# First convolution in sixteen 32x32 tiles, read from raw units in place

### What is the reference?

```python
def _L0_conv_ref(x, w_experts, bias, fc_w, fc_b):
    pooled = x.mean(axis=(2, 3))
    routing = jax.nn.softmax(pooled @ fc_w.T + fc_b, axis=1)
    kernels = jnp.einsum('bn,noihw->boihw', routing, w_experts)
    xp = jnp.pad(x, ((0, 0), (0, 0), (1, 1), (1, 1)), mode='reflect')
    out = jax.vmap(conv_one)(xp, kernels)          # 3x3, one kernel per image
    return out + bias[None, :, None, None]
# L1, L2: 3x3 circular convolution, written with FFTs; L3: 5 taps down the diagonal
def _gn(v, G=8, eps=1e-5):                         # over channel pairs and all pixels
    ...
x = x + _L0_conv_ref(_gn(x), L0_conv_w_experts, L0_conv_bias, L0_conv_fc_w, L0_conv_fc_b)
x = x + _L1_conv_ref(_gn(x), L1_conv_weight)
x = x + _L2_conv_ref(_gn(x), L2_conv_weight)
x = x + _L3_conv_ref(_gn(x), L3_conv_filter_w)
```

### What was edited?

Layer 0 no longer reads shifted copies. A unit's 64 rows of contraction are split in two matmuls of 32 partitions: the output rows that lie across two units take two rows from unit `u` and two from unit `u + 1`, both in place. The weights for that get a third block (`swap`, four small VectorE copies per image). The two parts add up in the same PSUM bank; "upper" parts run on row groups 1 and 3, "lower" parts on row groups 0 and 2, four rounds (`LAG`) later, so that a round has 16 matmuls of 32x32. The number of rounds is 96 + 4 for the layer. Ring copies and capture of layer 0 are gone; all 16 raw units have slots of their own. Nine units are resident, three are loaded at the end of layer 3, four at the start of layer 0, and the seven reads for statistics move from layer 2 to layer 0 of the image before.

```diff
 HALVES = 2 * UNITS
 SLOTS = 25
-RAW_SLOTS = (16, 17, 18, 19, 8, 21, 15, 14, 13, 12, 16, 17, 18, 19, 20, 21)
-FIRST_SLOTS = (9, 10, 11, 9, 10, 11, 9, 10, 11, 9, 10, 11, 13, 14, 15)
+RAW_SLOTS = (21, 19, 16, 17, 18, *range(5, 16))
 PAD = 4
 WP = 518
 LEAN = 3
@@ -23,19 +22,24 @@
 EXPERTS = 3
 RING = 3
 RING_SLOTS = (16, 17, 18)
-CAPTURE_SLOTS = (23, 19, 20)
+CAPTURE_SLOTS = (None, 19, 20)
 STAGE_SLOTS = (22, 23, 24, 20)
 STAGES = len(STAGE_SLOTS)
-LATE = 10
-PEEKED = (10, 11, 12, 13, 14, 15, 4)
-PEEK_AT = (0, 1, 2, 6, 7, 8, 11)
+PEEKED = (5, 6, 7, 8, 9, 10, 11)
+PEEK_AT = (4, 5, 6, 8, 9, 10, 12)
 PEEKS = 3
-RESIDENT = (5, 3, 0, 1, 2, 6, 7, 8, 9)
+RESIDENT_FIRST = 5
+RESIDENT = (0, 1, 2, 3, 4, 15, 14, 13, 12)
+AT_END = (5, 6, 7)
+STREAMED = (8, 9, 10, 11)
+LAG = 4
+UPPER = 2
 BUFS = 4
 LAST = 3
 ROWS = 8
 SQUARE_COLS = TAPS * Q
 EXPERT_COLS = 3 * SQUARE_COLS
+FIRST_COLS = 3 * SQUARE_COLS
 TURNS = 3
...
-        CAPTURE_DMAS = ((2, 2), (1, 3), (2, 2))
+        CAPTURE_DMAS = ((0, 0), (1, 3), (2, 2))
...
-            def first_rows(following):
-            def first_capture(following):
...
+            def load_streamed(img, u):
                 pool.dma_start(slot_run(native(0, u)), dram_unit(x, img, u)).then_inc(raw_in[u], DMA)
...
             with pool.Fori(0, N_IMG) as img:
-                for layer in range(LAST):
-                    if layer > 0:
-                        inverse_root(layer_level(img, layer))
-                    if layer == 2:
-                        capture(img, 2)
+                for u in range(UNITS):
+                    if u < len(STREAMED):
+                        with pool.If(img > 0):
+                            load_streamed(img, STREAMED[u])
+                    if u + RESIDENT_FIRST < UNITS:
+                        reflect_raw(img, u + RESIDENT_FIRST)
+                    if u == PEEK_AT[0]:
                         with pool.If(img > 0):
                             for b in range(PEEKS):
                                 level = pool.to_reg(img * (out_uses(b) * DMA))
                                 pool.wait_ge(filled, 1)
                                 pool.wait_ge(x_out[b], level)
+                    if u in PEEK_AT:
+                        with pool.If(img < N_IMG - 1):
+                            peek_next(img, PEEK_AT.index(u))
+                    wrap_unit(img, 1, u)
+                    if u >= UNITS - RING:
+                        next_rows(img, 1, u - (UNITS - RING))
+                    if u == UNITS - 2:
+                        capture(img, 1)
+                with pool.If(img < N_IMG - 1):
+                    load_after(img, 0, 0, HALVES - 1)
+                for layer in range(1, LAST):
...
-                    for u in range(4):
+                    for u in range(RESIDENT_FIRST):
                         reflect_raw(img + 1, u)
                     level = pool.to_reg(img + 1)
                     pool.wait_ge(filled, 1)
                     pool.wait_ge(edge_conv, level)
-                    for u in (6, 7, 8, 9, 4):
-                        load_after(img, u, LAST, 2 * ORDER.index(native(0, u) - 1) + 1)
+                    for u in RESIDENT[RESIDENT_FIRST:]:
+                        load_after(img, u, LAST, 2 * ORDER.index(u - 1) + 1)
                 inverse_root(layer_level(img + 1, 0))
                 with pool.If(img < N_IMG - 1):
-                    first_rows(img + 1)
-                    for u in range(4, LATE):
-                        reflect_raw(img + 1, u)
-                    first_capture(img + 1)
+                    for u in AT_END:
+                        load_after(img, u, LAST, 2 * 14 + 1)
...
-                    if layer == 2 and n - 6 in [2 * u for u in PEEK_AT]:
+                    if layer == 0 and n - 6 in [2 * u for u in PEEK_AT]:
...
-                weights(square_w[:, :], mixed_w[:, 0:2 * SQUARE_COLS], eye_sq[:, 0:2 * SQUARE_COLS]).then_inc(weights_done, 1)
+                small(img, weights(square_w[:, 0:2 * SQUARE_COLS], mixed_w[:, 0:2 * SQUARE_COLS], eye_sq[:, 0:2 * SQUARE_COLS]))
+                swap = square_w[:, 2 * SQUARE_COLS:]
+                nc.vector.tensor_copy(swap[0:Q], square_w[Q:SIDE, 0:SQUARE_COLS])
+                nc.vector.tensor_copy(swap[Q:SIDE], square_w[0:Q, 0:SQUARE_COLS])
+                nc.vector.tensor_copy(swap[SIDE:SIDE + Q], square_w[SIDE + Q:P, 0:SQUARE_COLS])
+                nc.vector.tensor_copy(swap[SIDE + Q:P], square_w[SIDE:SIDE + Q, 0:SQUARE_COLS]).then_inc(weights_done, 1)
...
+            def quarter_products(u, h, k, rows, from_k, s, slot):
+
+                part = slice(Q * rows, Q * rows + Q)
+                seam = u == UNITS - 1 and h == 1 and k == K - 1
+                at = (1 if seam else 2) * SQUARE_COLS if s else 0
+                return [(square_w[part, at + Q * t:at + Q * t + Q], image[part, slot, from_k, PAD + t - 1:PAD + t - 1 + W]) for t in range(TAPS)]
+
+            def upper_rows(n, t):
+
+                u, m = divmod(n, 2)
+                for j in range(2):
+                    for s in range(2):
+                        for h in range(2):
+                            cg, k, rows = 2 * j + s, 2 * m + j, 2 * h + 1
+                            last = nc.tensor.matmul(psum[Q * cg:Q * cg + Q, n % 4, h, :], *quarter_products(u, h, k, rows, k, s, native(0, u))[t],
+                                                    start=(t == 0), stop=False, tile_position=(Q * rows, Q * cg), skip_group_check=True)
+                return last
+
+            def lower_rows(n, t):
+
+                u, m = divmod(n, 2)
+                for j in range(2):
+                    for s in range(2):
+                        for h in range(2):
+                            cg, k = 2 * j + s, 2 * m + j
+                            from_h, from_k, from_u = h, k, u + s
+                            if from_u == UNITS:
+                                from_h, from_k = following(0, h, k)
+                                from_u = 0
+                            rows = 2 * from_h
+                            last = nc.tensor.matmul(psum[Q * cg:Q * cg + Q, n % 4, h, :], *quarter_products(u, h, k, rows, from_k, s, native(0, from_u))[t],
+                                                    start=False, stop=(t == TAPS - 1), tile_position=(Q * rows, Q * cg), skip_group_check=True)
+                return last
+
+            def first_layer(img):
+
+                rounds = TAPS * HALVES
+                for r in range(rounds + LAG):
+                    if r < rounds:
+                        n, t = divmod(r, TAPS)
+                        if t == 0 and n == 2:
+                            level = pe.to_reg(square_layers(img, 0))
+                            pe.wait_ge(filled, 1)
+                            pe.wait_ge(square_offset_done, level)
+                        if t == 0 and n >= 4:
+                            level = pe.to_reg(evict_level(img, 0, n - 4))
+                            pe.wait_ge(filled, 1)
+                            pe.wait_ge(evicted, level)
+                        if t == 0 and n == 0:
+                            level = pe.to_reg(img * UNITS + 1)
+                            pe.wait_ge(filled, 1)
+                            pe.wait_ge(padded[0], level)
+                        last = upper_rows(n, t)
+                        if t == TAPS - 1:
+                            last.then_inc(upper_done, UPPER)
+                    if r >= LAG:
+                        n, t = divmod(r - LAG, TAPS)
+                        if t == 0 and n % 2 == 0 and n // 2 + 2 <= UNITS:
+                            level = pe.to_reg(img * UNITS + (n // 2 + 2))
+                            pe.wait_ge(filled, 1)
+                            pe.wait_ge(padded[0], level)
+                        if t == 0:
+                            level = pe.to_reg(img * (UPPER * HALVES) + UPPER * (n + 1))
+                            pe.wait_ge(filled, 1)
+                            pe.wait_ge(upper_done, level)
+                        last = lower_rows(n, t)
+                        if t == TAPS - 1:
+                            last.then_inc(conv_done, 1)
+
...
-                for layer in range(LAST):
-                    if layer > 0:
-                        level = pe.to_reg(evict_level(img, layer - 1, HALVES - 1))
-                        pe.wait_ge(filled, 1)
-                        pe.wait_ge(evicted, level)
-                        moments(img, layer)
-                        level = pe.to_reg(layer_level(img, layer))
-                        pe.wait_ge(filled, 1)
-                        pe.wait_ge(weights_done, level)
+                first_layer(img)
+                for layer in range(1, LAST):
+                    level = pe.to_reg(evict_level(img, layer - 1, HALVES - 1))
+                    pe.wait_ge(filled, 1)
+                    pe.wait_ge(evicted, level)
+                    moments(img, layer)
+                    level = pe.to_reg(layer_level(img, layer))
```

(69 more changed lines are left out.)

45 lines of the change are left out of this document (1 added, 44 removed).

### What did one profiled run look like?

How to read it: one execution, slowest core, us unless ns; L and a number is a source line. 1 busy time by engine, 2 the same in 40 slices (tenths; PEclk the granted TensorE clock), 3 DMA queues, 4 the chain that set the end, 5 groups by cost and what they waited for, 6 DMA issues and landing times.

```text
span 3358.3 us, 123648 instructions
## 1 busy us (share of the span) xinstructions
PE 2873.8 (86%) x51470; PEld 1224.6 (36%) x51470; DVE 1455.6 (43%) x2600; ACT 1155.2 (34%) x1099; POOL 712.7 (21%) x2177
## 2 busy tenths in 40 slices
PE   1799987998889988798888998789987899879998
PEld 0244332443335432334323343234432343324453
DVE  5345533445334453344523545244542445424431
ACT  0233242333433334242332423333343332423334
POOL 2222212212122121221212212222122221222211
PEclk9899998999999999899998999899998999889999
DMA  7977699776987769977598786987869778697644
GB/s 265 214 194 206 183 330 216 193 199 186 331 220 198 209 191 331 217 193 211 194 312 206 201 220 218 300 197 192 231 247 269 189 197 224 247 268 179 171 135 203
DMA packets 123232, 745.98 MB, mean 222 GB/s; under 512 B 31856, under 2 KB 32496, under 8 KB 34928
## 3 DMA queue, kind: packets, MB, share of 16 engines
q0 software_dynamic: 64240, 397.89, 43.0%
q1 hardware_dynamic: 58368, 339.46, 33.6%
HBM read 195.36 MB, written 134.49 MB: 98 GB/s over the span
## 4 chain that ended last, share of the span: by engine, by line
PE 74%; DMA 13%; issue 5%; DVE 3%; SPq 2%; ACT 1%; POOL 1%; DVEq 0%; ACTq 0%; POOLq 0%
PE psum L891 62%; PE psum L920 11%; DMA image<-image 9%; DMA out<-image 3%; DMA image<-x 1%; SPq L257 1%; DVE early_agg L684 1%; ACT image L566 1%; DVE stats L680 1%; SPq L255 1%; DVE stats L679 1%; ACT image L582 1%; PE psum L937 0%; PE psum L1019 0%; POOL image L441 0%
## 5 line engine op out<-in xcount | busy, mean ns | idle before, releaser
L891 PE MATMUL psum<-image,square_w 64*32 64x512 f32 x40960 | 2334.3, 610 | 256.5 <-DMA image<-image 119.6
L891 PEld LDWEIGHTS psum<-image,square_w 64*32 64x32 f32 x40960 | 997.3, 109 | 1560.2 <-issue 1532.3
L566 ACT ACTIVATE image<-psum,square_offset 128x1024 f32<-128x1024 f32 x768 | 857.3, 1116 | 1772.4 <-PE psum L891 1565.0
L679 DVE BATCH_NORM_STATS2 stats<-image 128x6 f32<-128x512 f32 x768 | 533.3, 694 | 1396.3 <-ACT image L566 1394.9
L680 DVE BATCH_NORM_STATS2 stats<-image 128x6 f32<-128x512 f32 x768 | 519.5, 676 | 0.0
L920 PE MATMUL psum<-image,diagonal_w 64*32 64x512 f32 x8192 | 491.2, 626 | 29.8 <-POOL image L375 25.7
L441 POOL DMA_DIRECT2D image<-image x360 | 178.9, 497 | 1568.8 <-PE psum L891 1205.1
L662 DVE BATCH_NORM_STATS2 raw_stats<-image 128x6 f32<-128x512 f32 x512 | 312.0, 678 | 156.3 <-DMA image<-x 141.6
L582 ACT ACTIVATE image<-psum,offset 128x1024 f32<-128x1024 f32 x232 | 256.8, 1114 | 312.0 <-PE psum L920 138.4
L920 PEld LDWEIGHTS psum<-image,diagonal_w 64*32 64x32 f32 x8192 | 168.9, 111 | 297.6 <-issue 295.4
L443 POOL DMA_DIRECT2D image<-image x360 | 177.8, 494 | 4.7 <-issue 1.8
(11 more groups left out here) (84 smaller groups left out, 484.5 us busy)
## 6 DMA issues: line engine op xcount, KB each, us to landing
image<-image SPq DMA_DIRECT2D x752, 259.0 KB, 5.6
image<-image POOLq DMA_DIRECT2D x744, 259.0 KB, 5.7
image<-x POOLq DMA_DIRECT2D x183, 1036.0 KB, 11.2
out<-image SPq DMA_DIRECT2D x128, 1024.0 KB, 9.5
image<-image SPq DMA_DIRECT2D x16, 194.2 KB, 5.2
image<-image POOLq DMA_DIRECT2D x16, 194.2 KB, 4.3
image<-image POOLq DMA_DIRECT2D x32, 64.8 KB, 5.6
image<-image SPq DMA_DIRECT2D x16, 64.8 KB, 5.8
```

The source lines that it names most:

```text
L566: nc.scalar.activation(image[:, u, 2 * m:2 * m + 2, at:at + W], psum[:, n % 4, :, :], ACT.Identity, bias=square_offset[:, :], scale=1.0).t ...
L679: nc.vector.bn_stats(stats[:, u, 2 * m, :], image[:, u, 2 * m, at:at + W])
L891: last = nc.tensor.matmul(psum[Q * cg:Q * cg + Q, n % 4, h, :], *p[t], start=(t == 0), stop=(t == taps(layer) - 1), tile_position=(SIDE * ...
```

### How fast was the old version?

| | |
|---|---|
| median of three runs | 3367.28 us (3361.99 to 3378.25) |
| profiled execution | 3359.97 us, span 3358.3 us |
| TensorE matmuls | 2873.8 us busy, 86% of the span |
| TensorE weight loads | 1224.6 us, 36% |
| VectorE, ScalarE, GpSimd | 43%, 34%, 21% |
| DMA within SBUF, SyncE and GpSimd queues | 752 + 744 issues of 259 KB, and some smaller |
| loads of x, stores of out | 183 of 1036 KB, 128 of 1024 KB |
| chain that ended last | TensorE 74%, DMA 13%, issue 5% |
| longest waits of the layer 0 to 2 matmuls (L891) | DMA within SBUF 119.6 us, ScalarE in layer 3 (L582) 50.1 us |

### What happened to the run time?

Run time went up by 1.5%.

| | before | after |
|---|---|---|
| median | 3364.64 us (four runs, 3354.59 to 3378.25) | 3415.78 us (four runs, 3412.16 to 3416.39) |
| ratio after to before | | 1.0147, 95% interval 1.011 to 1.0185 |
| span of the profiled execution | 3358.3 us | 3414.0 us |

The account below looks back on a forecast made before the run. The prediction held that TensorE sets the pace everywhere, in layer 0 also waiting for shifted copies. Sum: 3367 - 162 (layer 0) - 24 (layer 3) + 15 (late loads, weight preparation) = about 3196 us, range 3140 to 3320.

Parts of the forecast that it names:

- issue should hold: Layer 0: 64 matmul and weight-load instructions issue in 0.856 us, a pair in 27 ns, as one-column matmuls took 15 ns each.
- The gain of the copies: Layer 0 without shifted copies: 100 rounds, 85.6 us instead of 105.91, gaining 20.3 us an image, 162 us in eight.
- The term of 24 us for layer 3: Layer 3 loses the early ring copies and one load: 2 to 4 us an image, some 24 us.
- The 15 us taken back: Some 15 us added to the sum for loads arriving late in layer 0 and a longer weight preparation.
- The other side that I named: Layer 0: sixteen tiles don't overlap fully, a round takes 1.2 us, layer 120 us, kernel about 3480; slower had chance 0.20.

### Why was the prediction wrong?

**The main cause.** The change doubles TensorE's instructions in layer 0, and TensorE can't be kept supplied with them, nor get through them, in the time that the array needs for the columns. With layer 0 on eight 64x32 tiles that read the same units in place (half of its output rows are then wrong) and everything else of the change kept, layer 0 took 85.6 us instead of 121.9 and the kernel 3121.3 us instead of 3415.8. With these same wide tiles and each matmul split in two of half the columns, so that the columns stayed and the count doubled, layer 0 took 113.6 us and the kernel 3341.6. In the profile the instruction queue moved 430 packets before and 526 after: 96 more of 16 KB, 12 an image. The Trainium skill, "Vector Engine (DVE) Microarchitecture Reference", Why there are multiple struct shapes, has every instruction at 64 bytes; the trace agrees, as 12 packets of 16,384 bytes are just the 1536 more matmul and 1536 more weight-load records of a layer.

**Where the 36.3 us between the sixteen tiles and the wide ones go.** Three parts can be read off the traces.

- Late packets beside loads, 14.0 us. When a 1 MB load of x was under way, the packet of 256 instructions started only 0.4 to 0.5 us before the load landed (third image), TensorE took its next instruction 2.2 to 2.4 us after the packet's start, and so stood for 1.4 to 2.3 us. With those loads cut to 16 columns layer 0 took 107.9 us instead of 121.9 and had no such hole; 8.1 of the 14.0 us are holes over 0.9 us and the rest is slower rounds beside the loads.
- A slower steady pace, 15.6 us. With small loads, each of the 31 half units (three rounds) behind the first took 3.09 us in the mean, against 2.59 with wide tiles. It goes with the number of instructions, since wide tiles with split columns took 3.0 us where no load ran. But late packets aren't its cause: the starts of matmuls were spread evenly from one packet to the next (46 to 52 in each of the 4 us behind one packet), and half units of 3.17 us and of about 3.0 us followed each other in turn. With the columns halved as well TensorE did run dry once a packet, as one came each 4.1 us, and half units still took 3.07 us in the mean; between the holes a round took 0.69 us instead of 1.03. That the two limits lie so close together is chance.
- The start of the layer, 6.7 us. The first eviction came 12.1 us after the first matmul, against 5.4 with wide tiles. The lower parts run four rounds behind the upper ones, so the first four rounds fill half the tiles, and in the changed kernel the clock stayed at its lower level, 1.2 GHz, for 10.6 us of the layer in the mean, against 4.6 with wide tiles; no run took the two apart.

**The step that failed** is "issue should hold", the step that let sixteen tiles stream in the time of eight; with it a gain of 162 us in layer 0 became a loss of 100. It took 82 one-column matmul records in 1.22 us, 15 ns a pair, as a rate for the layer. That burst of some 160 instructions is shorter than one packet of 256; it shows how fast TensorE takes short instructions that are there, not how fast new ones arrive beside other DMA traffic, nor at what pace it gets through 64 of them with 512 columns each. The layer has over 6000. What the runs showed in its place: a round of 64 instructions took 1.03 us instead of 0.856 even where none was late, and 1.2 us in the mean beside DMA traffic (3.6 us a half unit). The page of the kernel before did hold a hint: 430 instruction packets, and 3.4 us that a packet would last, against busy DMA engines.

**The gain of the copies was real and larger than forecast.** I had said that layer 0 would fall to 85.6 us if sixteen tiles streamed as eight do: 100 rounds of 0.856 us. Without copies and with wide tiles it was 85.6, but that the numbers agree is luck: it has 96 rounds, 82.2 us at that pace, and 3.4 us more, most of it at the lower clock of its start. Layer 0 had been 109.4 us in the mean before, not 105.9: the window that I read left out the last half unit, with which that image took 108.4. So leaving the copies out is worth 24 us an image if it costs no instructions. The round of 0.856 us was read from a window cut short in the same way (layer 1, 84.6 us and not 82.18), with the slow start in it; the errors cancel, as a half unit of three rounds took 2.58 us there.

**Would sixteen tiles overlap?** In a burst, yes. After a hole the trace shows sixteen matmul records starting within 0.12 us (936.25 to 936.36), each some 0.6 us long. The Trainium skill, "TensorE: Matmul & The Clock Gate", Part 3: Packing small matmuls, reports that a 4x4 pack runs 10.6 times as fast and that starts follow each other by about 4 ns. The trace shows overlap too, but with 7.5 ns between starts, and that is what counts here; no run measured the gain of a pack alone. In the steady stretches sixteen tiles took 1.03 us a round and not 0.856, so they didn't stream as eight do; as eight wide tiles with split columns took 1.0 us, this isn't a matter of sixteen tiles alone.

**The term of 24 us for layer 3** was 5 us in the layer (69.4 to 68.8) and 12 between the layers of two images. The 15 us taken back for late loads and a longer weight preparation didn't show: with wide tiles and the same loads no matmul inside layer 0 waited for data, and the way from layer 3 to the next layer 0 got shorter. Not in the sum were layer 2, which is 30 us shorter in all now that the seven reads for statistics have left it, and the start, which is 11 us shorter and has no ring copies now; that these are the causes is argued, and no run took them alone. Against them, the way from layer 0 to layer 1 grew by 2.1 us an image, as the last of these reads now has its statistics just ahead of the layer's own. The chain of waits of the kernel after shows them in between:

```profile
1019.75 1.12 ACT image L500
...
1021.58 0.68 DVE stats L614
1022.26 2.37 DVE raw_stats L596 x4
1024.63 1.69 DVE early_agg L618
```

In the last image, which has no such reads, the way took 7.9 us, in those before it 10.1.

**The other side that I named**, a round of 1.2 us and layer 0 at 120 us, is near what happened (121.9 us); slower had a chance of 0.20. Its reason was that sixteen tiles don't overlap fully because twice the instructions are in flight. For the 14 us beside loads the reason is another, late packets; for the slower steady pace no run confirms or excludes it. Its 3480 us left out the 45 us net by which the other stages got shorter, and took layer 0 before at 105.9 us instead of 109.4.

**What stays open** is what holds a round of 64 instructions at 1.03 us when none is late, and why its half units alternate between 3.17 and 3.0 us. Open are also why, with half the columns, a packet started only 1.4 us after TensorE had started again, although the DMA engines were nearly idle, and by which arbitration a packet waits behind a load of x. A version with right results on wide tiles in place wasn't tried either.

### What carries over to other kernels?

Count instructions per microsecond of an engine, not only its busy time. Here TensorE took no more than some 62 to 64 instructions per us over longer stretches (the 192 of a half unit in 3.1 us with sixteen tiles, in 3.0 with split columns, a packet of 256 in 4.1 us with half the columns), and some 53 beside other DMA traffic (192 in 3.6 us). So float32 matmuls of 512 columns on eight tiles (32 instructions a round of 0.856 us) were safe and the same work on sixteen tiles wasn't. A short burst proves nothing about a long stretch. Waits of the kind "issue" in which weight loads stop too, near the end of a large load, were the sign of late instructions. Halving the work per instruction isn't enough to find the limit, as another one of nearly the same size can take its place: look at where in the time between two packets the engine stands.

### What was not expected of the hardware?

- Instruction packets of 16 KB took about 1 us each by their DMA records, yet came only every 4.1 us when TensorE ran dry after each of them, with the DMA engines nearly idle; TensorE started again only 2.5 us after a packet's start. Single packets followed each other by as little as 3.3 us in the changed kernel.
- Half the columns in all matmuls of a layer saved 5 of 122 us, as launch gaps (no start of a matmul or weight load for over 0.9 us) grew from 8.1 to 28.8 us.
- 28 more wait groups in a layer of sixteen-tile rounds changed the kernel's time by nothing that can be measured (3412.94 against 3415.78 us).
- At the start of layer 0 the clock stayed at its lower level for longer while only half the tiles were in use. Windows of the kernel after, with the granted clock before the last two columns:

```profile
899.00:903.00 4.00, 3.91 (x40) 1.26 (x48) 0.00 (x0) 0.00 (x0) 0.00 (x0) 0.50 1.02 418
903.00:907.00 4.00, 4.00 (x56) 1.62 (x48) 0.00 (x0) 0.00 (x0) 0.00 (x0) 0.50 0.93 389
907.00:911.00 4.00, 4.00 (x101) 2.53 (x83) 0.00 (x0) 0.00 (x0) 0.00 (x0) 0.71 0.10 37
```

With eight wide tiles from the start, and about the same idle time before (6.5 us against 6.3), it was back at 2.4 GHz some 5 us after the first matmul:

```profile
831.00:833.00 2.00, 2.00 (x24) 0.51 (x16) 0.00 (x0) 0.00 (x0) 0.00 (x0) 0.50 1.02 412
833.00:835.00 2.00, 2.00 (x40) 1.01 (x32) 0.00 (x0) 0.75 (x1) 0.00 (x0) 0.80 1.00 422
835.00:837.00 2.00, 2.00 (x48) 1.14 (x40) 1.29 (x2) 0.47 (x2) 0.00 (x0) 1.00 0.76 315
```
